# Last attention of a fused four-layer block: values and output projection in three fp16 passes of split operands, query projection two units ahead

**Profiler page.** The page is one execution under the profiler, slowest core; times in us unless marked ns, Lnnn a source line. Parts: engine busy times, 40 slices in busy tenths (PEclk is TensorE's granted clock), DMA queues, the critical chain, the costliest instruction groups (busy, mean ns, idle before and its releaser), DMA issues.

```text
span 3818.3 us, 49095 instructions
## 1 busy us (share of the span) xinstructions
PE 3081.4 (81%) x18130; PEld 1775.2 (46%) x18130; DVE 2452.9 (64%) x4273; ACT 1605.7 (42%) x2429; POOL 845.9 (22%) x1293
## 2 busy tenths in 40 slices
PE   3899898884688884787886448899998899987998
PEld 1333566652344441565665214444444444443565
DVE  4799679988566665788887335555555555544333
ACT  3000144444255551287888524333333333334343
POOL 2444100000000000156666512112121221211000
PEclk8899999996799997898998679999999999998999
DMA  7221111112011103000000130000000000011000
GB/s 254 80 82 63 36 49 50 50 47 77 20 29 24 29 10 119 1 1 1 2 1 1 31 109 1 6 0 6 6 1 6 1 6 6 1 42 50 12 16 16
DMA packets 50475, 128.23 MB, mean 34 GB/s; under 512 B 6176, under 2 KB 19296, under 8 KB 48864
## 3 DMA queue, kind: packets, MB, share of 16 engines
q1 hardware_dynamic: 42208, 96.11, 8.1%
q10 hardware_dynamic: 8064, 29.36, 2.5%
HBM read 114.84 MB, written 4.19 MB: 31 GB/s over the span
## 4 chain that ended last, share of the span: by engine, by line
PE 35%; DVE 19%; issue 11%; ACT 6%; DMA 1%; POOL 1%; DVEq 0%; SPq 0%; ACTq 0%; POOLq 0%
PE psum L1091 7%; PE psum L2365 5%; PE psum L2342 4%; PE psum L1890 4%; PE psum L2378 3%; ACT area_g L1963 2%; PE psum L1902 2%; DVE small L2624 2%; DVE area_c L2017 2%; ACT xn L2477 2%; PE psum L1313 2%; PE psum L1332 2%; DVE area_a L1649 1%; PE psum L2352 1%; PE psum L1292 1%
## 5 line engine op out<-in xcount | busy, mean ns | idle before, releaser
L2624 DVE TENSOR_REDUCE small<-psum 128x1 f32<-128x384 f32 (+1 forms) x256 | 158.9, 621 | 448.0 <-PE psum L2343 447.9
L1963 ACT ACTIVATE area_g<-area_a 128x2048 bf16<-128x2048 f32 x156 | 310.5, 1995 | 33.9 <-DVE area_a L2035 29.6
L1890 PE MATMUL psum<-area_c,ident_bf 128*128 128x128 bf16 x3584 | 246.9, 233 | 93.4 <-DVE area_c L2017 93.2
L511 PE MATMUL psum<-area_b,area_g 128*128 128x512 f32 x640 | 281.4, 599 | 16.4 <-DVE area_g L460 8.3
L1890 PEld LDWEIGHTS psum<-area_c,ident_bf 128*128 128x128 bf16 x3584 | 229.3, 105 | 123.1 <-DVE area_c L2017 116.4
L172 POOL TENSOR_TENSOR rstd<-mean_var,eps_col 128x2 f32<-128x2 f32 x65 | 16.3, 251 | 1144.6 <-DVE mean_var L577 528.3
L2378 PE MATMUL psum<-area_c,stage 128*128 128x512 f32 x512 | 247.4, 607 | 0.7 <-ACT stage L2493 0.7
L2365 PE MATMUL psum<-area_g,area_b 128*128 128x512 f32 x448 | 207.5, 603 | 43.5 <-issue 43.5
L2342 PE MATMUL psum<-area_b,stage 128*128 128x512 f32 (+1 forms) x512 | 239.5, 550 | 0.0
L655 PE MATMUL psum<-xT_high,area_a 128*128 128x256 f16 x1024 | 237.7, 280 | 1.4 <-DVE xT_low L592 1.4
L655 PE MATMUL psum<-xT_low,area_a 128*128 128x256 f16 x1024 | 237.2, 280 | 0.0
(11 more groups left out here) (375 smaller groups left out, 7194.2 us busy)
## 6 DMA issues: line engine op xcount, KB each, us to landing
stage<-in_w ACTq DMA_DIRECT2D x24, 512.0 KB, 4.7
stage<-in_w SPq DMA_DIRECT2D x24, 512.0 KB, 3.7
area_g<-in_toeplitz SPq DMA_DIRECT2D x32, 256.0 KB, 3.5
area_b<-in_ctxT SPq DMA_DIRECT2D x16, 512.0 KB, 3.8
area_b<-area_b SPq DMA_DIRECT2D x24, 256.0 KB, 3.7
x_stream<-in_x SPq DMA_DIRECT2D x4, 1024.0 KB, 9.1
area_c<-in_ctxT SPq DMA_DIRECT2D x4, 1024.0 KB, 15.6
area_g<-in_ctx SPq DMA_DIRECT2D x8, 512.0 KB, 6.6
```

The source lines that it names most:

```text
L511: last = nc.tensor.matmul(psum[:, 4 * par + m, :], toep[:, par, (m - k) * P:(m - k + 1) * P], kv[:, par, k, :], start=(k == 0), stop=(k == m))
L1890: last = nc.tensor.matmul(psum[:, 1, t_ * P:(t_ + 1) * P], identb[:, :], above5[:, t_, c * P:(c + 1) * P], start=(c == 0), stop=(c == KE - 1))
L1963: nc.scalar.activation(junk5[t_], z5[b % 3][:, t_, :], ACT.Sign, bias=fine5[:, par, t_:t_ + 1], scale=-1.0, accum_out=signs5[:, t_:t_ + 1] ...
L2624: nc.vector.tensor_reduce(nmax6[:, n % 2:n % 2 + 1], psum[:, 2 + n % 2, 0:nk], AX.X, ALU.min).then_inc(sig("nmax6_ready"), 1)
```

**Timings so far.**

- median of 3 runs (lowest to highest): 3816.61 us (3813.73 to 3821.81)
- profiled execution, its span: 3820.11 us, 3818.3 us
- busy over the span: PE, DVE, ACT, POOL: 81%, 64%, 42%, 22%
- busy in 3200 to 3300 us (inside the stage): PE, DVE, ACT, POOL: 88.75, 57.13, 40.10, 20.90 us
- granted TensorE clock there: 1.00
- first and last values matmul of the stage: 2304.5 and 3554.7 us

**Task.**

```python
def _L3_xattn_ref(x, h_ctx_kv, wq, wk, wv, wo, wk_ctx, wv_ctx, q_norm_w, k_norm_w):
    ...
    q = (x @ wq).reshape(B, L, NUM_HEADS, HEAD_DIM)          # 16 heads of 128, 4 of keys and values
    k = (x @ wk).reshape(B, L, NUM_KV_HEADS, HEAD_DIM)
    v = (x @ wv).reshape(B, L, NUM_KV_HEADS, HEAD_DIM)
    ...                                                      # norms of q and k, keys and values of the context
    q = q * cos + rotate_half(q) * sin
    k = k * cos + rotate_half(k) * sin
    k_full = jnp.concatenate([k_ctx, k], axis=1)             # 256 keys of the context, 256 of x
    ...
    scores = jnp.einsum('blhd,bmhd->bhlm', q, k_full) * scale + mask
    probs = jax.nn.softmax(scores, axis=-1)
    out = jnp.einsum('bhlm,bmhd->blhd', probs, v_full)
    out = out.reshape(B, L, NUM_HEADS * HEAD_DIM)
    return out @ wo
...
x = x + jnp.tanh(g_xattn[3]) * _L3_xattn_ref(_layernorm(x, axis=-1), ctx_2048, ...)
```

**Patch.** The probabilities, the values, the attention's output and the output weight are each held as two fp16 parts, high and low, and the two products become three fp16 passes each (high x high and the two mixed ones). ScalarE evicts the high part of every head's probabilities and VectorE subtracts to get the low part; the same pair makes the parts of the output and of the values. The output weight is loaded in eight chunks and split during the projections ahead of the first unit, with its squares summed in an earlier stage. The query projection moves from h = 0, one unit ahead, to h = 3, two units ahead, and VectorE's work on the query from h = 1 and 2 to h = 0 and 1. The scales that keep the parts in fp16's range are left out below.

```diff
         LATER = [("w2_syn", c, ACT.Abs) for c in range(8)] + [("w2_out", c, ACT.Abs) for c in range(8)] + \
-                [("w3_q", c, ACT.Square) for c in range(8)] + [(n, c, ACT.Square) for n in ("w3_k", "w3_kc", "w3_v", "w3_vc") for c in range(2)]
+                [("w3_q", c, ACT.Square) for c in range(8)] + [(n, c, ACT.Square) for n in ("w3_k", "w3_kc", "w3_v", "w3_vc") for c in range(2)] + \
+                [("w3_o", c, ACT.Square) for c in range(8)]
...
-                    if j in (1, 3, 5):
-                        sum_later(act, 4 * b + j // 2)
+                    if j in (1, 2, 3, 5, 6):
+                        sum_later(act, 5 * b + (1, 2, 3, 5, 6).index(j))
...
-                    if j == 6:
-                        sum_later(act, 4 * b + 3)
...
+        prep6o = add_prep(6, [("w3_o", 8, "split", flat(area_c, 0, 8192), flat(area_c, 16384, 8192))],
+                          [(n, view(area_b, at_, [CH])) for n, at_ in enumerate((24576, 28672, 40960, 45056))], True)
...
-        w3_o = view(area_c, 0, [KE, D])
+        w3_o = [view(area_c, at_, [KE, D], F16) for at_ in (0, 16384)]
...
-        pT6 = view(area_g, 0, [4, 4 * P]).rearrange("p n (h q) -> p n h q", h=4)
+        pT6 = view(area_g, 0, [2, 4, 4 * P], F16)
...
-            sp.dma_start(view(area_c, 0, [8192]), t["w3_o"]).then_inc(sig("w3_o_loaded"), 16)
+            for j, pas, k, c in prep6o[1][:4]:
+                load_chunk(sp, j, prep6o[0][k][0], c)
...
                 if b == 1:
-                    sp.wait_ge(sig("ctx_part_low_ready"), B + TT)
+                    for j, pas, k, c in prep6o[1][4:]:
+                        load_chunk(sp, j, prep6o[0][k][0], c)
+                    sp.wait_ge(sig("stage_free"), prep6o[1][-1][0] + 1)
...
             def values(u):
                 b, w, t_, g = place(u)
-                pe.wait_ge(sig("pT6_ready"), 2 * u + 2)
-                pe.wait_ge(sig("pT6_odd_ready"), 2 * u + 2)
+                pe.wait_ge(sig("pT6_high_ready"), 4 * u + 4)
...
-                for k in range(nb):
-                    last = nc.tensor.matmul(psum[:, 6, :], v6[:, b % 2, k, g * P:(g + 1) * P], pT6[:, k].rearrange("p h q -> p (h q)"),
-                                            start=(k == 0), stop=(k == nb - 1))
+                for vp, pp in ((0, 0), (1, 0), (0, 1)):
+                    if pp:
+                        pe.wait_ge(sig("pT6_ready"), 4 * u + 4)
+                    for k in range(nb):
+                        last = nc.tensor.matmul(psum[:, 6, :], v6[:, b % 2, k, vp, g * P:(g + 1) * P], pT6[:, pp, k, :],
+                                                start=(vp + pp + k == 0), stop=(pp == 1 and k == nb - 1))
                 last.then_inc(sig("o6_ready"), 1)
...
             def project_out(u, half):
...
-                    pe.wait_ge(sig("w3_o_loaded"), 16)
+                    pe.wait_ge(sig("stage_free"), prep6o[1][-1][0] + 1)
                 if half == 0:
-                    pe.wait_ge(sig("oT6_ready"), u + 1)
+                    pe.wait_ge(sig("oT6_high_ready"), u + 1)
...
-                for h in (2 * half, 2 * half + 1):
-                    last = nc.tensor.matmul(psum[:, 1, :], oT6[:, h, :], w3_o[:, 4 * g + h, :], start=(g == 0 and h == 0),
-                                            stop=(g == G3 - 1 and h == 3))
+                for op, wp in ((0, 0), (0, 1), (1, 0)):
+                    if op and half == 0:
+                        pe.wait_ge(sig("oT6_ready"), u + 1)
+                    for h in (2 * half, 2 * half + 1):
+                        last = nc.tensor.matmul(psum[:, 1, :], oT6[:, op, h, :], w3_o[wp][:, 4 * g + h, :],
+                                                start=(g == 0 and h == 0 and op + wp == 0),
+                                                stop=(g == G3 - 1 and h == 3 and op == 1))
                 if half:
                     last.then_inc(sig("y6_ready"), 1)
...
+            project_q(1)
             scores(0)
             for n in range(4 * UNITS):
                 u, h = divmod(n, 4)
...
                 if h == 0:
                     if u:
                         values(u - 1)
-                    if u + 1 < UNITS:
-                        project_q(u + 1)
                 if h == 1:
                     if u:
                         project_out(u - 1, 0)
...
                 if h == 3:
                     if u:
                         project_out(u - 1, 1)
+                    if u + 2 < UNITS:
+                        project_q(u + 2)
...
-                nc.scalar.activation(v6[:, b % 2, key_block(j), :], psum[:, 0, :], ACT.Copy,
-                                     scale=S1("v6" if j < 4 else "vc6")).then_inc(sig("v6_ready"), 1)
+                nc.scalar.activation(v6[:, b % 2, key_block(j), 0, :], psum[:, 0, :], ACT.Copy,
+                                     scale=S1("v6" if j < 4 else "vc6")).then_inc(sig("v6_high_ready"), 1)
...
-                nc.scalar.activation(pT6[:, 0:nb, h, :], psum[:, 4 + n % 2, 0:nb * P].rearrange("p (n q) -> p n q", q=P),
-                                     ACT.Copy).then_inc(sig("pT6_odd_ready"), 1)
+                nc.scalar.activation(pT6[:, 0, 0:nb, h * P:(h + 1) * P], psum[:, 4 + n % 2, 0:nb * P].rearrange("p (n q) -> p n q", q=P),
+                                     ACT.Copy, scale=PV6).then_inc(sig("pT6_high_ready"), 1)
...
-                nc.scalar.activation(oT6, psum[:, 6, :].rearrange("p (h q) -> p h q", h=4), ACT.Copy).then_inc(sig("oT6_ready"), 1)
+                nc.scalar.activation(oT6[:, 0], psum[:, 6, :].rearrange("p (h q) -> p h q", h=4), ACT.Copy,
+                                     scale=1.0 / PV6).then_inc(sig("oT6_high_ready"), 1)
+            def output_high(n):
+                j, pas, k, c = prep6o[1][n]
+                act.wait_ge(*chunk_loaded(j))
+                nc.scalar.activation(prep6o[0][k][3][:, c * CH:(c + 1) * CH], staged[j][1], ACT.Copy,
+                                     scale=S1("s_w3_o")).then_inc(sig("prep_high"), 1)
...
             for j in range(8):
...
                     value_in(0, j)
                 else:
                     key_in(0, j)
+                output_high(j)
...
+            query_in(1)
...
                 if h == 0:
                     if u:
                         out_in(u - 1)
-                    if u + 1 < UNITS:
-                        query_in(u + 1)
...
+                if h == 3 and u + 2 < UNITS:
+                    query_in(u + 2)
...
-                if n % 2:
-                    turned(n)
+                turned(n)
...
-            def turned(n):
+            def turned_low(n):
...
-                dve.wait_ge(sig("pT6_ps_ready"), n + 1)
-                if u and h == 0:
-                    dve.wait_ge(sig("o6_ready"), u)
-                nc.vector.tensor_copy(pT6[:, 0:nb, h, :], psum[:, 4 + n % 2, 0:nb * P].rearrange("p (n q) -> p n q", q=P)).then_inc(sig("pT6_ready"), 1)
+                dve.wait_ge(sig("pT6_high_ready"), n + 1)
+                nc.vector.scalar_tensor_tensor(out=pT6[:, 1, 0:nb, h * P:(h + 1) * P],
+                                               in0=psum[:, 4 + n % 2, 0:nb * P].rearrange("p (n q) -> p n q", q=P), scalar=PV6,
+                                               in1=pT6[:, 0, 0:nb, h * P:(h + 1) * P], op0=ALU.mult,
+                                               op1=ALU.subtract).then_inc(sig("pT6_ready"), 1)
+            def out_low(u):
+                dve.wait_ge(sig("oT6_high_ready"), u + 1)
+                nc.vector.scalar_tensor_tensor(out=oT6[:, 1], in0=psum[:, 6, :].rearrange("p (h q) -> p h q", h=4), scalar=1.0 / PV6,
+                                               in1=oT6[:, 0], op0=ALU.mult, op1=ALU.subtract).then_inc(sig("oT6_ready"), 1)
+            def value_low(b, j):
+                dve.wait_ge(sig("v6_high_ready"), 4 * b + j // 2 + 1)
+                nc.vector.scalar_tensor_tensor(out=v6[:, b % 2, key_block(j), 1, :], in0=psum[:, 0, :],
+                                               scalar=S1("v6" if j < 4 else "vc6"), in1=v6[:, b % 2, key_block(j), 0, :],
+                                               op0=ALU.mult, op1=ALU.subtract).then_inc(sig("v6_ready"), 1)
...
+            def output_low(n):
+                j, pas, k, c = prep6o[1][n]
+                HI6[0] += 1
+                dve.wait_ge(sig("prep_high"), HI6[0])
+                nc.vector.scalar_tensor_tensor(out=prep6o[0][k][4][:, c * CH:(c + 1) * CH], in0=staged[j][1], scalar=S1("s_w3_o"),
+                                               in1=prep6o[0][k][3][:, c * CH:(c + 1) * CH], op0=ALU.mult,
+                                               op1=ALU.subtract).then_inc(sig("stage_free"), 1)
...
             low_ctx(0)
...
             query_begin(0)
             query_end(0)
             key_out(0, 0)
+            output_low(0)
+            value_low(0, 1)
             x_stats(1)
+            output_low(1)
             for j in (2, 4, 6):
                 key_begin(0, j)
                 key_end(0, j)
```

(58 more changed lines are left out.)

**Effect.** The kernel now needs 4.7% less time.

The changed kernel takes 3640.64 us (median of 4 runs, 3640.32 to 3641.34) against 3816.26 us: 0.9534 of the time, 95% interval 0.9522 to 0.9546.

A forecast was written before the change was run, and what follows sets the result against it. TensorE was taken to set the loop's pace. From 3816.6 us, 106 us went for 56 units and 8 us for the last eight, and 8 us came back for splitting the output weight: about 3711, forecast 3712 us, range 3670 to 3765.

The forecast's parts named there:

- Removing the query's wait: In the attention loop, projecting the query earlier removes TensorE's 41.1 us wait for the query's last multiply, 1.2 us per unit.
- The fp16 passes: In the loop's values and output projection, three fp16 passes cost 0.645 us for 0.86 us in fp32, saving 1.6 us per unit.
- new waits: In the loop, a wait at the second head and lesser waits give back 0.9 us per unit.
- The wait that was feared: At the second head, the third pass waits for VectorE's low part of the output; 0.9 us, lesser waits included.
- The last eight units: At the loop's end, where no key projection fills TensorE, each unit gains only about 1 us.
- Splitting the output weight ahead of the loop: Before the loop, eight added VectorE passes of about 1.3 us, partly hidden, cost 8 us.
- The rival, VectorE's queue holding up every head: In the loop, VectorE's in-order queue delays every head by 1 us, ending slower at some 3900 us; chance of slower 0.04.

**Why the prediction was wrong in size.**

The direction was right, the size was not: 104 us forecast, 175.6 us measured. Of the 72 us between, 38 us lie in the first 55 units of the loop's 64 (143.5 us gained where the forecast had 106 us, for 56) and 34 us in the last eight (41.9 us gained where it had 8 us). The main cause of the gain is where the query's operations stand, and it shows only when VectorE's place for them moves as well. With the query's move alone the kernel took 3704.52 us, 117 us less than before (3821.92 us on that chip). With the fp16 passes alone it took 3772.72 us, 49 us less, so the move is worth some 132 us on top of them. The changed kernel with only VectorE's share of the query put back took 3767.66 us, 127 us more than with it. So two thirds to three quarters of the gain come from the query's move and the rest from the passes.

- **Removing the query's wait: right that it goes, low in size, and put down to the projection alone.** The forecast took 1.2 us per unit, by moving the query projection ahead. With the move alone the first 55 units took 998.74 us instead of 1083.25 us, 1.54 us per unit: the query's wait (52.3 us there, 0.95 us per unit), the wait for the key copy, which the forecast did not count (16.5 us, 0.30 us per unit), and 18.5 us less of TensorE's busy time, while the wait ahead of the values grew by 2.1 us. Why the busy time fell is not shown. Projecting early did not bring this by itself. With TensorE two units ahead and VectorE's two query steps at their old turns, TensorE still waited 87.4 us for the query and 25.3 us for the key copy. VectorE works through its list in order, and the query's last addition and multiply stood behind the third head's scaling, which waits for that head's softmax. One turn earlier they are done before TensorE comes. VectorE's operations can stand there without holding VectorE up only if the projection is done by then, so both halves of the move should have their part; moving VectorE's steps without TensorE's was not tried. The Trainium skill, in "TensorE: Matmul & The Clock Gate", section "Architectural detail: the array is 16× 32×32, not 1× 128×128", calls VectorE's queue strictly first in, first out; the order of VectorE's operations in the stretches of the traces read here agrees.

- **The fp16 passes: the price was right, what they give back was too high.** The forecast took 0.216 us per fp16 matmul and 0.86 us per fp32 one, 1.6 us less per unit. In the trace after, half an output projection takes 1.29 us instead of 1.72 us, just that. The Trainium skill states in "FP8 and Floating Point Precision", section "TensorE Precision Notes", that true fp32 is four passes through the array; 0.86 / 0.216 = 4.0 agrees. Against the kernel with the query's move alone, the passes shorten the first 55 units from 998.74 to 939.71 us, 1.07 us per unit. So about 0.5 us per unit is missing from the 1.6 us, where 0.9 us had been taken off for new waits: TensorE's busy time fell by 1.42 us per unit and its waits grew by 0.32 us. The wait that was feared, at the second head for the output's low part, exists, but costs 15.9 us in 55 units, 0.29 us each; with VectorE's share of the query put back no matmul waits for it, which fits VectorE's queue at the first head as its cause.

- **The last eight units: the step that failed most.** The forecast gave them 1 us each, since no key projection fills TensorE there. They gained 41.9 us, 5.2 us each, and 34.7 us of it with the query's move alone. Without that filling little hid the query's wait: it was 27.2 us in seven units, up to 4.1 us at a time, and the granted clock of the stretch was 0.89. In the changed kernel the wait is 4.7 us and the clock 1.00. With the query of just these eight units put back, the kernel took 3677.87 us, 37 us more; the stretch took 155.76 us instead of 121.95 us, at a clock of 0.88. The 41.1 us of waiting that the forecast divided by 34 units came from a window in which three of these units held 11.8 us of it; it was read as an even 1.2 us per unit, and was 0.95 us in the first 55 and 3.9 us in those three.

- **Splitting the output weight ahead of the loop: about right.** +8 us was forecast; the first values start 7.6 us later.

- **The rival, VectorE's queue holding up every head: not borne out.** VectorE's busy share in the first 55 units rose from 600.74 of 1083.25 us (55%) to 707.73 of 939.71 us (75%), and TensorE's waits for it there are 15.9 us for the output's low part and 3.2 us for scaled probabilities, against 52.3 us for the query and 16.5 us for the key copy before.

**What to carry to other kernels.**

When the profile names an operation of an in-order engine as what ended a wait, look at what stands ahead of that operation in its engine's list before moving the work that feeds it; here, with the feed early already, the place in the list was worth 127 us. Average a wait over a stretch only when the stretch is uniform: a loop's last rounds, where prefetching stops, can hide a wait of four times the size. An fp32 product that sets TensorE's pace can be had for three quarters of its time in three fp16 passes, if the engines that split the operands have room.

**What had not been expected of the hardware.**

A wait of some 4 us in each unit costs more than itself. Four kernels wait up to 4.1 or 4.2 us for the query in the last eight units: the kernel before, the one with the fp16 passes alone, the changed kernel with the query of just these units put back, and the one with VectorE's share of the query put back. There the granted clock of that stretch is 0.88 or 0.89. In the changed kernel and the one with the query's move alone, whose longest wait there is 1.6 or 1.7 us, it is 1.00. In the first 55 units, where the query's wait is at most 2.4 us, it is 0.99 or 1.00 in all six. In the kernel before, the score matmul (two records) after a wait of 4.11 us took 1.91 us and the one ahead of it 1.02 us (timeline, TensorE's scores on either side of the wait):

```profile
3479.83 1.02 PE L2342 MATMUL psum<-area_b,stage 128*128 128x512 f32 x2
...
3486.20 1.91 PE L2342 MATMUL psum<-area_b,stage 128*128 128x512 f32 x2
```

The granted clock was 1.00 from 3476.00 to 3485.40 us and 0.54 from 3485.46 to 3488.50 us: the step from 2.4 to 1.2 GHz. The score matmul at 3490.70 us took 1.02 us again. The Trainium skill says in "TensorE: Matmul & The Clock Gate", section "What's actually happening", that "the default state is throttled, and activity releases the throttle"; these rows agree, in that the clock was low after the idle stretch and came back as TensorE worked on.
